# Attention levels: one of the two operand multiplies on GpSimd, in between its indirect writes

## The diff under test

The `k` multiplies go from VectorE's program to GpSimd's, with a semaphore of their own (`grown_k`) that TensorE waits for beside `grown`; the products of gates raise `prod_ready` for GpSimd. GpSimd's program in one loop pass is: the `k` multiplies of levels 1, 2, 4 and 8, then one indirect write and level 16, one write and level 32, one write and level 64, and the fourth write.

```diff
# GpSimd
+                def grow(n, size, b):
+                    if not live(v_):
+                        return
+                    need(pool, f"lv{size}", v_ * 2 + b + 1)
+                    if size == 1:
+                        need(pool, "a_ready", v_ + 1)
+                        need(pool, "prod_ready", v_ * 12)
+                    else:
+                        need(pool, "prod_ready", v_ * 12 + 2 * (n - 1) + b + 1)
+                    block = af if size == 1 else prod[size][:, :]
+                    blocks = LP // size
+                    tr = halves(block[:, b * blocks:(b + 1) * blocks], 1)[1]
+                    kl = halves(kf[:, b * LP:(b + 1) * LP], size)[0]
+                    if size == 64:
+                        kl, tr = kl[:, 0:1], tr[:, 0:1]
+                    shape = [P, blocks // 2 if size < 64 else 1, size]
+                    pool.tensor_tensor(kl, kl, tr.to_broadcast(shape), ALU.mult).then_inc(s["grown_k"], 1)
+
+                def send(m):
+                    if live(y):
+                        if m == 0:
+                            need(pool, "slot_ready", y + 1)
                         pool.indirect_dma_start(
...
+                for n in range(4):
+                    for b in range(BU):
+                        grow(n, 1 << n, b)
+                for n in range(4, 7):
+                    send(n - 4)
+                    for b in range(BU):
+                        grow(n, 1 << n, b)
+                send(3)
# TensorE
                         need(pe, "grown", v_ * LV + 2 * (n - 1) + b + 1)
+                        need(pe, "grown_k", v_ * LV + 2 * (n - 1) + b + 1)
...
                         need(pe, "grown", v_ * LV + 12 + b + 1)
+                        need(pe, "grown_k", v_ * LV + 12 + b + 1)
# VectorE
                     if size == 1:
+                        need(dve, "grown_k", v_ * LV)
                         need(dve, "near_placed", v_ * 4)
...
-                        tt(prod[2 * size][:, b * half:(b + 1) * half], tl[:, :, 0], tr[:, :, 0], ALU.mult)
+                        tt(prod[2 * size][:, b * half:(b + 1) * half], tl[:, :, 0], tr[:, :, 0], ALU.mult)\
+                            .then_inc(s["prod_ready"], 1)
...
-                    tt(qr, qr, tl.to_broadcast(shape), ALU.mult)
+                    last = tt(qr, qr, tl.to_broadcast(shape), ALU.mult)
                     if size == 1:
                         need(dve, "diag_ready", v_ * 2 + b + 1)
-                    last = tt(kl, kl, tr.to_broadcast(shape), ALU.mult)
```

More of the change, by code:

```diff
@@ L209, in bass_audio_tower_kernel @@
             q_mm k_mm a_mm v_mm q_ready k_ready a_ready v_ready
-            qs_ready lv1 lv2 lv4 lv8 lv16 lv32 lv64 lv128 diag_ready grown near_placed far_placed cross_placed
+            qs_ready lv1 lv2 lv4 lv8 lv16 lv32 lv64 lv128 diag_ready prod_ready grown grown_k near_placed far_placed cross_placed
             av den_ready rden_ready h3
@@ L360, in _, with halves @@
             pool.wait_ge(s["pads_ready"], PADS)
+            def halves(ap, size):
+                x = ap.rearrange("p (n two c) -> p n two c", two=2, c=size)
+                return x[:, :, 0, :], x[:, :, 1, :]
             def body(u, par):
[L363 to L368, removed]
+                v_, y = u - 2, u - 4
+                vp, yp = par, par
+                kf = k[vp][:, :, :].rearrange("p b t -> p (b t)")
+                af = a[vp][:, :, :].rearrange("p b t -> p (b t)")
+                def grow(n, size, b):
[19 more added lines that the diff above has]
+                            need(pool, "slot_ready", y + 1)
                         pool.indirect_dma_start(
@@ L1021, in body @@
                 wp, vp, yp, zp = 1 - par, par, 1 - par, par
-                kf = k[vp][:, :, :].rearrange("p b t -> p (b t)")
                 af = a[vp][:, :, :].rearrange("p b t -> p (b t)")
@@ L1041, in level @@
                     tl, tr = halves(block[:, b * blocks:(b + 1) * blocks], 1)
-                    ql, qr = halves(qs[vp][:, b * LP:(b + 1) * LP], size)
-                    kl, kr = halves(kf[:, b * LP:(b + 1) * LP], size)
+                    qr = halves(qs[vp][:, b * LP:(b + 1) * LP], size)[1]
                     if size < 64:
                         half = blocks // 2
-                        tt(prod[2 * size][:, b * half:(b + 1) * half], tl[:, :, 0], tr[:, :, 0], ALU.mult)
-                    else:
-                        ql, qr, tl = ql[:, 1:2], qr[:, 1:2], tl[:, 1:2]
-                        kl, kr, tr = kl[:, 0:1], kr[:, 0:1], tr[:, 0:1]
+                        tt(prod[2 * size][:, b * half:(b + 1) * half], tl[:, :, 0], tr[:, :, 0], ALU.mult)\
+                            .then_inc(s["prod_ready"], 1)
+                    else:
+                        qr, tl = qr[:, 1:2], tl[:, 1:2]
                     shape = [P, blocks // 2 if size < 64 else 1, size]
-                    tt(qr, qr, tl.to_broadcast(shape), ALU.mult)
+                    last = tt(qr, qr, tl.to_broadcast(shape), ALU.mult)
                     if size == 1:
                         need(dve, "diag_ready", v_ * 2 + b + 1)
-                    last = tt(kl, kl, tr.to_broadcast(shape), ALU.mult)
                     if size < 32:
```

## The program it belongs to

```python
q = relu(x_seq @ Wq.T + bq); k = relu(x_seq @ Wk.T + bk)
v = x_seq @ Wv.T + bv;       a = sigmoid(x_seq @ Wa.T + ba)
def step(carry, inp):                      # over the time steps of a sequence
    s, z = carry
    q_t, k_t, v_t, a_t = inp
    s = a_t[:, :, None] * s + k_t[:, :, None] * v_t[:, None, :]
    z = a_t * z + k_t
    num = einsum('bi,bij->bj', q_t, s)
    den = sum(q_t * z) + EPS
    return (s, z), num / den
```

## Baseline

| what | number |
|---|---|
| time, median of 3 | 685.8 us |
| profiled execution | 684.67 us, span 682.8 us, mean granted clock 0.866 |
| busy over the span | PE 492.2, VectorE 445.6, ScalarE 304.7, GpSimd 156.8 us |
| busy in 300 to 500 us | VectorE 192.05, PE 159.85, ScalarE 148.27, GpSimd 61.00 of 200 us; clock 0.97 |
| `qs` and `k` multiplies of 128x128 | 192 each, 51.1 and 51.0 us, 266 ns each |
| the stage's slot indices | 16, from 301.5 to 564.9 us |
| PE, matmuls of level 32, 64 and 128 in one unit | 0.73, 0.99 and 0.90 us |

### Profiler output for the unedited kernel

One profiled execution on the slowest core, in us unless ns is written; L12 is line 12 of the kernel. 1 busy time (PEld: TensorE's weight loads), 2 busy tenths in 40 slices (PEclk: granted clock), 3 DMA queues, 4 the chain that ended last, 5 costly groups with the idle time before them and its releaser, 6 DMA issues.

```text
span 682.8 us, 14411 instructions
## 1 busy us (share of the span) xinstructions
PE 492.2 (72%) x5098; PEld 307.3 (45%) x5098; DVE 445.6 (65%) x2147; ACT 304.7 (45%) x656; POOL 156.8 (23%) x159
## 2 busy tenths in 40 slices
PE   4799999999984367877877778778787545735400
PEld 2344444444431235555555556556555443735300
DVE  5744536354544246999999999999998741944420
ACT  0123232323232345677777777777776454311000
POOL 2000000000000000022222332332322222677774
PEclk9999999999996566999999999999999656986555
DMA  4041212121100000011111110110000003510000
GB/s 148 18 173 39 77 39 78 39 74 43 39 1 0 24 9 9 10 31 39 36 34 34 33 29 27 31 32 26 21 22 22 18 20 118 190 42 29 28 19 1
DMA packets 26438, 29.08 MB, mean 43 GB/s; under 512 B 5255, under 2 KB 20853, under 8 KB 26112
## 3 DMA queue, kind: packets, MB, share of 16 engines
q1 hardware_dynamic: 21584, 23.32, 11.1%
q0 software_dynamic: 4352, 4.47, 2.2%
q10 hardware_dynamic: 432, 0.38, 0.2%
HBM read 15.01 MB, written 17.69 MB: 48 GB/s over the span
## 4 chain that ended last, share of the span: by engine, by line
DVE 20%; ACT 15%; POOL 11%; PE 8%; issue 7%; DMA 1%; ACTq 0%; SPq 0%; DVEq 0%
POOL out L382 9%; DVE k L1054 4%; DVE ln_stats L1064 3%; ACT L782 3%; ACT L787 3%; ACT attn L779 3%; DVE near L1059 2%; DVE pay L1113 2%; ACT attn L794 2%; PE pair L544 2%; ACT a L785 2%; DVE ln_agg L1069 1%; DVE prod L1046 1%; DVE qs L1051 1%; PE pair L547 1%
## 5 line engine op out<-in xcount | busy, mean ns | idle before, releaser
L369 POOL DMA_INDIRECT slots<-pay,slot x64 | 81.8, 1278 | 483.2 <-DVE slot L1166 468.6
L418 PE MATMUL pair<-xin,wconv 128*128 128x470 f32 x256 | 115.2, 576 | 8.8 <-DMA ssm_out<-in_ssm_out 8.8
L418 PEld LDWEIGHTS pair<-xin,wconv 128*128 128x128 f32 x256 | 49.9, 195 | 63.1 <-issue 54.4
L528 PE MATMUL pair<-u,wqkav 128*128 128x470 f32 x96 | 55.5, 663 | 21.6 <-ACT ffn L744 16.1
L382 POOL DMA_INDIRECT out<-res,u x56 | 54.9, 980 | 29.4 <-issue 16.7
L1051 DVE TENSOR_TENSOR qs<-qs,prod 128x128 f32<-128x128 f32 x192 | 51.1, 266 | 3.7 <-PE pair L499 3.3
L490 PE MATMUL pair<-qs,k 128*32 128x32 f32 x2560 | 44.7, 202 | 9.0 <-DVE near L1059 7.8
L1054 DVE TENSOR_TENSOR k<-k,prod 128x128 f32<-128x128 f32 x192 | 51.0, 266 | 0.0
L948 DVE TENSOR_TENSOR u<-pair,rstd 128x470 f32<-128x470 f32 x16 | 10.4, 648 | 58.6 <-ACT rstd L703 58.6
L490 PEld LDWEIGHTS pair<-qs,k 128*32 128x32 f32 x2560 | 32.9, 114 | 30.6 <-issue 13.6
L658 PE MATMUL pair<-wexp_c,ut 128*128 128x128 f32 x128 | 24.8, 355 | 27.3 <-DVE res L1243 27.3
(11 more groups left out here) (232 smaller groups left out, 1134.2 us busy)
## 6 DMA issues: line engine op xcount, KB each, us to landing
slots<-empty SPq DMA_DIRECT2D x12, 393.0 KB, 3.7
xin<-in_x SPq DMA_DIRECT2D x15, 249.0 KB, 3.0
u<-slots SPq DMA_DIRECT2D x14, 262.0 KB, 4.0
wsel<-in_we SPq DMA_DIRECT2D x32, 64.0 KB, 2.7
out<-plain SPq DMA_DIRECT2D x16, 128.0 KB
out<-plain SPq DMA_DIRECT2D x16, 107.0 KB
wexp<-in_wexp SPq DMA_DIRECT2D x1, 1024.0 KB, 4.8
bexp<-in_bexp SPq DMA_DIRECT2D x1, 1024.0 KB, 6.9
```

The costliest lines, as they stand in the source:

```text
L369: pool.indirect_dma_start(out=slots, out_offset=bass.IndirectOffsetOnAxis(ap=slot[yp][:, m:m + 1], axis=0), in_=pay[yp][:, m, :], in_offse ...
L418: mm = pe.matmul(psH[par][:, 0:W], wconv[:, j, :], xin[par][:, :, 2 * j:2 * j + L], start=(j == 0), stop=(j == TAPS - 1))
L528: pe.matmul(two(bk[i % 2][:, 0:W]), wqkav[:, i, :], u3[wp][:, :, 0:L], start=True, stop=True)\
```

## Timing with the edit

Run time went up by 2.0%.

The changed kernel takes 698.13 us (median, 696.96 to 701.89) beside 684.77 us for the kernel before in the same comparison: a ratio of 1.0203, with an interval of 1.0163 to 1.0243. It is slower by 2.0%, with 1.6 to 2.4% as the interval. The profiled execution, from which the changed kernel's rows are, has a span of 700.1 us (682.8 before); it is the slowest of the five and the one with the lowest mean granted clock (0.834, the others 0.842 to 0.853).

The account below looks back on a forecast made before the run. VectorE's program order was taken as the bound, 18.54 us a unit; +2.5 us of chain minus 1.6 saved, about +0.9 us for 14 units, +13 us, and as much again for hold-ups, gave 705 us, range 678 to 738 us.

Parts of the forecast that it names:

- VectorE's order bounds the stage: Steady part: 18.54 us a unit in VectorE's program order; twelve k steps and two shorter ones removed, about 2.7 us.
- GpSimd's multiply takes about 0.4 us, a pair 0.8: Moved k multiplies: estimated from a 0.20 us memset of 128 elements; a pair adds a handoff of about 0.2 us.
- Three writes lengthen the chain: Levels 16 to 64 wait behind indirect writes: about 4.9 us for three, the stretch 10.3 us, +2.5 us a unit.
- The 7.85 us: Kernel before, slot index to the next unit's first level (467.15 to 475.00): the stretch put at 10.3 us after the change.
- the 1.74 us read from the kernel before: GpSimd's indirect writes: time from one write's start to the next (467.56 to 469.30), giving about 4.9 us for three.
- Levels 1 to 8 truly save 1.6 us a unit: Levels 1 to 8 on GpSimd fit beside VectorE's other work, so eight k steps, 1.6 us, are saved.
- The sum: Whole stage: +2.5 - 1.6, about +0.9 us for each of 14 units, +13 us; forecast 705 us.
- as much again for hold-ups: VectorE instructions with two SBUF inputs held up by GpSimd's reads: would add as much again as +13 us.
- The other side: GpSimd's writes are only descriptor work, overlapped by the next multiply: most of 2.7 us kept, near 655 us; faster by over 1% 0.17.

Follow-up runs that it names:

- spare multiplies: The kernel before, plus 14 multiplies a unit on GpSimd that nobody waits for, with spare operands and destinations; 724.78 us, ratio 1.0573.
- spare fills: The kernel before, plus GpSimd fills of 410 (360) elements, about 0.45 us each, that read nothing and nobody waits for; 716.41 us, ratio 1.045.

## Afterwards

### Why the prediction was right, and where its terms were not

The main cause of the slowdown is the place of the indirect writes in GpSimd's order, each in front of a pair of `k` multiplies (one level, two sequences) that TensorE waits for; most of the time it cost came with a lower TensorE clock. The changed kernel is slower than the kernel before by a ratio of 1.0203. With the writes left out it is faster, 0.9887; with the same writes each one place later, 0.9986; with the four writes in a row after the last pair, 1.0402. In the last two nothing but the place of the writes differs from the change.

The prediction had the first half of this and not the second. In the units that ran wholly at the full clock of 2.4 GHz a unit takes 18.62 us in the changed kernel, 18.04 without the writes and 18.41 before the change: there the writes' place costs 0.58 us, and the whole change 0.21. But only two of eleven units ran so in the changed kernel, against eight before and eight without the writes; the other nine took 19.99 us. So of the 1.32 us by which the mean unit grew, about 1.1 go with the lower clock. The mean clock from 301 to 519 us was 0.97 before, 0.89 in the changed kernel, 0.97 without the writes, 0.96 with each write one place later and 0.91 with the writes last, so its fall goes with where the writes stand; what in TensorE's work brought it down is not shown.

1. *VectorE's order bounds the stage, and the change takes about 2.7 us a unit off it.* Right as a count, but little of it can be had. Without the writes the period (slot index to slot index) fell only from 18.42 to 18.15 us. VectorE's order was no longer the bound alone: some of its instructions were held up by GpSimd, it idled for 0.49 us ahead of the next unit's first product in most units, and in a unit with a lower clock it waited 1.12 us for TensorE's level 64 matmuls.

2. *GpSimd's multiply takes about 0.4 us, a pair 0.8.* Right: 449 ns a record, and a pair of 128x128 ends after 0.77 to 0.98 us. The Trainium skill (GPSIMD Engine Reference, "Performance versus the Vector engine") gives 4497 ns for 2048 fp32 elements, by which 128 elements would be 0.28 us, an estimate; the measured 0.45 us is longer.

3. *Three writes lengthen the chain from the slot index to the next unit's first level by 2.5 us.* The mechanism was right, the term too large: that stretch grew from 7.52 to 8.87 us, by 1.35, and at the full clock by 0.68 (7.40 to 8.08). The 7.85 us that the prediction started from is of one of the three units before whose clock fell. A write cost GpSimd about 1.2 us (a record of 1.0 and a gap of 0.16 before it), not the 1.74 us read from the kernel before, and the first write was hidden: in the unit with its slot index at 460.58 us the level 16 pair ended at 462.81, and TensorE, which had the router's matmuls to do until about 462.5, began level 32 at 462.60, 2.02 us after the slot index; without writes that was 1.86. The second and third write did the harm: TensorE then waited 1.35 us for the level 64 pair. In that unit its granted clock, 1.00 in the 2.9 us up to the end of that wait, was 0.57 in the next 2.7 us, and turning `u3`, its work between level 128 and the next unit, took 1.06 instead of 0.60 us. Such a slow stretch lies on the chain too, and the prediction had not counted it; in the two units at full clock the wait was 1.34 and 1.35 us, and the turning took 0.60.

4. *Levels 1 to 8 truly save 1.6 us a unit.* This step failed. From first level to slot index the changed kernel takes 10.86 us, the kernel before 10.90; at the full clock 10.54 and 11.00. With levels 1 to 8 alone on GpSimd the stretch fell by 0.75 us, and the time by 0.3% only. Part of the saving is held back by GpSimd's reads: a `qs` multiply that takes 0.28 us beside an idle GpSimd takes 0.55 us beside a multiplying one, and in the changed kernel the first two such instructions of a unit took 0.57 and 0.60 us. The Trainium skill (SBUF — State Buffer, "Who interferes with whom") says that a VectorE instruction with two SBUF inputs contends with a GpSimd instruction that reads SBUF and not with one that only writes it; the traces agree, with a longest `qs` multiply of 564 ns beside spare multiplies and 295 ns beside spare fills. With levels 1 to 8 alone on GpSimd, in one unit at full clock, the six `qs` multiplies of levels 2 to 8 took 0.52 us more of VectorE's order than before, and the stretch was 0.70 us shorter instead of 1.6; so these hold-ups are the larger part of what was lost there. How far they go in the changed kernel was not measured by a run of its own.

5. *The sum.* The prediction had +2.5 - 1.6, about +0.9 us a unit, and as much again for hold-ups, 705 us. Measured were +1.35 and nearly nothing saved, +1.32 us a unit, and 698.13 us. The direction came from the right cause. That the size came near is luck: the chain was priced too high, the saving too high as well, and about 1.1 us of the 1.32 go with a lower clock that the sum does not hold.

6. *The other side, writes that the next multiply overlaps.* It did not happen: in the changed kernel each pair begins when the write before it ends (a write from 461.00 to 462.01 us, the pair at 462.04).

### What to carry to other kernels

An instruction moved to a less busy engine joins that engine's program order: before moving it, list what already stands there, and whether a consumer waits for the moved work behind it. A long instruction in that order that nobody waits for soon, here an indirect write of 1.0 us, belongs behind the urgent work, one at a time, in the gaps that a trace shows; all of them in one place only move the wait. Work moved from VectorE to GpSimd is not all taken off VectorE when both read SBUF. And before a change of order is priced, compare stretches at the same granted clock: here 1.32 us a unit were 0.21 at the full clock.

### What the runs showed of the hardware that was not expected

A row of GpSimd fills, back to back, held up a VectorE tensor-scalar of 4 columns for 2.80 us, until the last fill had ended, and not only until the one that was running had: the fills are 0.44 to 0.48 us each. The Trainium skill (SBUF — State Buffer, "Who interferes with whom") names `tensor_scalar` among the instructions that can contend with GpSimd and says that the one behind is fully blocked; that it stays so through a whole row of instructions is what this run adds.

The records of a unit's first two indirect writes were 1.44 and 1.47 us in the kernel before and 1.01 and 1.06 us in the changed one, with the same operands; with only levels 1 to 8 moved and the writes in their old place they were 1.01 and 0.97 us. The cause was not found.
